# A fused layer norm, attention and gated linear layer on eight cores: the first gate sums and first output products read at the end of a slot, and bias rows, two normalizations and edge copies moved

## The chip, the cores and the metric

One Trainium2 chip, all 8 cores. Every core runs the same program on its own sequence of 1024 tokens; nothing is exchanged between cores. The time is device microseconds (us) of the slowest core, and of several runs the median counts.

## What is computed

```python
xn = layernorm(x)                        # x: 8 x 1024 x 512, one of the 8 per core
q, k, v = xn @ wq, xn @ wk, xn @ wv      # 32 query heads, 8 key/value heads of 16
q, k = rope(q), rope(k)
probs = softmax(causal(q @ k.T / 4))
s = (probs @ v) @ wo
g = silu(xn @ (weight * scale[:, None]).T + bias)
out = x + s * g
```

## The kernel before, in words

The 8 key/value heads times the 2 halves of the sequence are 16 steps. A step's score rectangle goes tile by tile of 128 keys; one such tile for four query heads is a slot z, 96 in all (FIRST holds the slot that each step begins with: 0, 4, ..., 32, 40, ..., 88). In each slot TensorE (PE) computes four score tiles ("ST", `scores`), ScalarE (ACT) takes the exponential of each into `probs`, and TensorE weighs the values with them two slots later ("PV", `weigh`). Between these, in an order written out beforehand (ORDER, built by `slot_ops`), TensorE does what other stages need:

- "A" pieces (`small`): score blocks of a later step, computed only so that VectorE (DVE) can take their maxima (L1007, a TENSOR_REDUCE into `mp`). ("A", 11, 4) is the fifth piece of step 11. GpSimd (POOL) splits a step's maxima into three bf16 parts ("S", `split_maxima`), TensorE turns them ("M", L912), ScalarE copies them, and SyncE (SP) sends them into `q_stack` ("MLOAD").
- "C" chunks (`chunk`): a quarter of a projection job. ("F", t) is the gate's linear layer of token tile t, ("W", t) the output product of a tile of the first half, ("WP", t) and ("WF", t) those of the second half, K, E, O and V the key, query and value projections.
- "T": transposes of the normalized tiles `xn` (L920).

TensorE's results lie in PSUM: three banks for scores, one for the weighted sums (`o_ps`), four in `pp` for all pieces and jobs. `place_banks` walks ORDER with assumed costs, guesses when each bank has been read, and gives each new piece the bank that it believes free the longest. BEFORE names the piece that held the bank ahead of it; TensorE waits until that one has been read (`wait_read`). Where the guess is too early, the piece waits. For a job that ends in slot z the planner frees its bank in slot z + 1, at a fraction REL_ACT = 0.33 or REL_DVE = 0.9 of that slot's operations.

Every engine runs its own fixed program. VectorE's is made by `run`: after each reduction of a slot it does one of the slot's side operations. Side operations that matter here: "Y" t adds the bias to the gate's sums in PSUM and writes `y_f` (L1087), which frees the bank of ("F", t); "W" t multiplies the output product with the gate (L1107), which frees the bank of ("W", t); both stand in the slot after the one in which their job ends, behind its first reduction. "NORM" t writes the normalized tile t into `xn[:, t % 2]` (L1038), so tile 6 needs tile 4's transposes done. "DT", "R" and "BT" turn and divide the weighted sums.

The prologue ahead of slot 0 computes the projections of the first half, the reductions of step 0, jobs ("F", 0) to ("F", 3) and six pieces of step 1. TensorE's order there is ... ("F", 1) chunk 3, ("A", 0, 3), ("A", 0, 4), ("F", 2) chunk 0, ..., ("M", 0), ("A", 1, 0), ("F", 3) chunk 2, ("A", 1, 1), ("A", 1, 2), ("A", 1, 3), ("F", 3) chunk 3, ("A", 1, 4), ("A", 1, 5), and then slot 0: ST, T 4, ("A", 1, 6), ST, T 5, ST, ("A", 1, 7), T 6, ST, ("A", 1, 8), T 7. ("F", 2) takes the bank of ("F", 0); T 4 takes that of ("A", 1, 3).

GpSimd's program at that point is G 0 (two `tensor_tensor`, L1304 and L1307), SPLIT 2 part 0 (L616), S 0, G 1, SPLIT 2 part 1, G 2, and then the masks of slot 0.

SyncE's queue holds the loads of x and weights, the scale rows (L749), and then, each waiting in turn, the stores of the key parts (STORE 0), their loads (KFIRST), the bias rows (BIAS, L699, 256 KB), the query loads (QLOAD), MLOAD 0, further stores, tables and QLOAD 4.

`KEDGE` copies the rows 96 to 127 of `k_stack` from a small table, for one or two heads (ScalarE, L1215); K_SPREAD says how many such copies a step has to wait for.

## Time and profile before

| | us |
|---|---|
| median of 3 runs (319.06 to 319.24) | 319.24 |
| the profiled execution, its own time | 318.76 |
| its span on the slowest core (core 1) | 316.7 |
| spans of the eight cores in it | 312.4 to 316.7 |
| busy: PE 302.3, DVE 238.7, ACT 208.5, POOL 132.4 | |

The span runs from the first to the last instruction of a core; 2.1 us of the profiled execution's time lie outside it. Busy time is the union of an engine's instructions. A matmul's end is modelled, so a TensorE that is "busy" need not be at its peak, and a wait shows as idle only as far as the matmuls before it have drained.

### The profile page before, as it was taken

Reading aid. Unit: us, or ns where it says so; the run is one execution under the profiler, and the core shown is the slowest. Engines: PE = TensorE matmul, PEld = TensorE weight load, DVE = VectorE, ACT = ScalarE, POOL = GpSimd, SP = SyncE. Lnnn points to the kernel's source line nnn. Section 1 sums busy time; section 2 is a strip of 40 time slices with the busy share of each in tenths; the row PEclk is TensorE's granted clock in tenths of the full one; section 3 lists DMA queues with packets and bytes.
Section 4 is the critical chain, followed back from the end, with each engine's and each line's share of the span. In section 5 each row is a group of like instructions: output and inputs, shape, how many; then the busy total and the mean of one; then the engine's idle time right before and its main releaser. Section 6 shows DMA issues by size and latency. Waiting matters only on the chain.

```text
span 316.7 us, 13895 instructions; the slowest of 8 cores (312.4 to 316.7 us)
## 1 busy us (share of the span) xinstructions
PE 302.3 (95%) x6063; PEld 180.9 (57%) x6063; DVE 238.7 (75%) x439; ACT 208.5 (66%) x451; POOL 132.4 (42%) x205
## 2 busy tenths in 40 slices
PE   7999998899999999999999999999999999999994
PEld 6956334476556765555657455556555555644560
DVE  3688678457998758888998867869999999920245
ACT  2153667556678748656686674766878887898950
POOL 5203878247567786435514133124122221212333
PEclk9999999999999999999999999999999999999998
DMA  7986663842133320830302004004020110000003
GB/s 167 319 286 146 121 137 94 160 96 55 50 61 96 92 73 24 192 95 5 85 4 55 2 4 121 4 3 120 5 55 2 29 31 7 2 4 2 3 2 132
DMA packets 16482, 23.30 MB, mean 74 GB/s; under 512 B 5230, under 2 KB 10278, under 8 KB 16294
## 3 DMA queue, kind: packets, MB, share of 16 engines
q1 hardware_dynamic: 15078, 20.64, 26.1%
q10 hardware_dynamic: 1344, 1.77, 1.8%
q8 instruction: 48, 0.79, 1.0%
q14 instruction: 12, 0.10, 0.1%
HBM read 16.18 MB, written 6.03 MB: 70 GB/s over the span
## 4 chain that ended last, share of the span: by engine, by line
PE 78%; DVE 9%; DMA 4%; ACT 4%; issue 3%; SPq 1%; POOL 1%; DVEq 0%; ACTq 0%; POOLq 0%
PE st L943 19%; PE pp L782 17%; PE o_ps L976 17%; PE pp L892 14%; DVE mp L1007 6%; ACT probs L1257 2%; PE pp L788 2%; PE pp L829 2%; PE pp L901 2%; DMA bias_bc<-bias 2%; DMA k_parts<-parts 2%; PE o_ps L986 1%; PE pp L920 1%; DVE y_f L1087 1%; PE pp L971 1%
## 5 line engine op out<-in xcount | busy, mean ns | idle before, releaser
L1257 ACT ACTIVATE probs<-st 128x512 f32<-128x512 f32 (+3 forms) x384 | 167.9, 492 | 65.4 <-PE st L943 63.0
L1007 DVE TENSOR_REDUCE mp<-pp 128x1 f32<-128x512 f32 (+10 forms) x297 | 172.3, 625 | 37.6 <-PE pp L901 25.9
L943 PE MATMUL st<-q_stack,k_stack 99*32 99x512 bf16 (+15 forms) x1536 | 131.6, 312 | 0.9 <-ACT probs L1257 0.6
L892 PE MATMUL pp<-k_stack,q_stack 96*32 96x512 bf16 (+15 forms) x1432 | 114.1, 312 | 1.9 <-DVE mp L1007 1.4
L1345 POOL TENSOR_SCALAR_AFFINE_SELECT probs<-probs 128x512 f32<-128x512 f32 x64 | 40.9, 638 | 104.1 <-ACT probs L1257 104.1
L976 PE MATMUL o_ps<-probs,v_ones 128*32 128x512 f32 (+3 forms) x704 | 78.3, 483 | 1.6 <-issue 1.6
L943 PEld LDWEIGHTS st<-q_stack,k_stack 99*32 99x32 bf16 x1536 | 56.4, 96 | 38.4 <-ACT probs L1257 15.9
L892 PEld LDWEIGHTS pp<-k_stack,q_stack 96*32 96x32 bf16 x1432 | 51.1, 95 | 40.0 <-issue 18.4
L901 PE MATMUL pp<-k_stack,q_stack 128*32 128x32 bf16 (+1 forms) x980 | 48.2, 186 | 0.7 <-issue 0.6
L901 PEld LDWEIGHTS pp<-k_stack,q_stack 128*32 128x32 bf16 x980 | 33.6, 97 | 14.9 <-issue 10.5
L782 PE MATMUL pp<-w_f,xn_T 128*32 128x512 f32 x256 | 33.5, 594 | 1.3 <-DVE y_f L1087 1.1
L782 PE MATMUL pp<-w_o,a_T 128*32 128x512 f32 x248 | 33.0, 592 | 0.0
L976 PEld LDWEIGHTS o_ps<-probs,v_ones 128*32 128x32 f32 x704 | 24.7, 109 | 8.2 <-issue 3.4
L1058 DVE STREAM_TRANSPOSE xn<-o_ps 128x512 f32<-128x512 f32 (+1 forms) x16 | 11.1, 691 | 17.3 <-PE o_ps L976 14.6
L782 PE MATMUL pp<-xn_T,w_qk 128*32 128x512 f32 x128 | 17.5, 593 | 0.0
L788 PE MATMUL pp<-xn_T,w_qk 128*128 128x128 f32 (+1 forms) x80 | 15.1, 342 | 0.2 <-ACT xn_T L1227 0.2
L1282 POOL CAST m_parts<-m_both 128x16 bf16<-128x16 f32 x8 | 1.6, 196 | 32.6 <-DVE m_both L1012 32.6
L1204 ACT CAST parts<-ev 128x1024 bf16<-128x1024 f32 (+1 forms) x12 | 10.6, 900 | 5.0 <-DVE ev L608 3.1
L788 PEld LDWEIGHTS pp<-xn_T,w_qk 128*128 128x128 f32 x80 | 10.5, 192 | 4.1 <-issue 3.8
L1227 ACT COPY xn_T<-pp 128x512 f32<-128x512 f32 x7 | 4.1, 584 | 10.8 <-PE pp L920 10.6
L782 PEld LDWEIGHTS pp<-w_o,a_T 128*32 128x32 f32 x248 | 9.1, 110 | 3.5 <-issue 1.8
L782 PEld LDWEIGHTS pp<-w_f,xn_T 128*32 128x32 f32 x256 | 7.5, 110 | 6.0 <-issue 3.0
(90 smaller groups left out, 267.8 us busy)
## 6 DMA issues: line engine op xcount, KB each, us to landing
q_stack<-q_parts SPq DMA_DIRECT2D x15, 192.0 KB, 3.9
q_parts<-parts SPq DMA_DIRECT2D x9, 256.0 KB, 4.4
x_t<-x SPq DMA_DIRECT2D x8, 256.0 KB, 6.8
q_stack<-q_parts SPq DMA_DIRECT2D x15, 128.0 KB, 3.7
out<-x_t SPq DMA_DIRECT2D x6, 256.0 KB, 2.3
w_qk<-wqk SPq DMA_DIRECT2D x5, 256.0 KB, 8.6
cos_sin<-rope_q SPq DMA_DIRECT2D x2, 512.0 KB, 7.0
w_f<-wf SPq DMA_DIRECT2D x1, 1024.0 KB, 12.2
```

The costliest lines, as they stand in the source:

```text
L782: mm = nc.tensor.matmul(to[rows, :], stationary[:, rows], moving, start=start, stop=stop)
L788: return nc.tensor.matmul(to, stationary, moving, start=start, stop=stop)
L829: mm = nc.tensor.matmul(pp[half * KROWS + j:half * KROWS + j + STRIP, bank, e * KCOLS:(e + 1) * KCOLS], w_qk[:, 4, i, e * KROWS + j:e * KR ...
L892: mm = nc.tensor.matmul(to[rows, 0:own], q_stack[0:DATA_ROWS, n % QBUF, mine], k_stack[0:DATA_ROWS, first // HALF, g, start:start + own], ...
L901: mm = nc.tensor.matmul(to[rows, own:width], q_stack[:, n % QBUF, mine], k_stack[:, first // HALF, g, None, last:last + STRIP].to_broadcas ...
L943: mm = nc.tensor.matmul(st[rows, unit % ST_BANKS, a[j]:b[j]], k_stack[0:ROWS, kt // HT, s % KV, keys_of_strip(kt, j)], q_stack[0:ROWS, s % ...
L976: mm = nc.tensor.matmul(o_ps[32 * h:32 * h + 32, first:first + n], v_ones[:, kt, s % KV, :], probs[:, z % PBUF, h, 0:n], start=(kt == 0), ...
L1007: nc.vector.tensor_reduce(mp[:, n % 2, 0 if edge else 1, block:block + count], got[:, 0:count * width].rearrange("p (b k) -> p b k", b=cou ...
L1058: nc.vector.transpose(o_t[:, n % 2, cols], sums_of(group(name))[:, cols]).then_inc(o_turned, 1)
L1204: nc.scalar.copy(parts[:, n % 2, part, :, cols], ev[:, n % 2, :, cols]).then_inc(part_copied[n], 1)
L1257: nc.scalar.activation(probs[:, z % PBUF, h, 0:n], st[:, unit % ST_BANKS, 0:n], ACT.Exp).then_inc(exp_done, 1)
L1345: nc.gpsimd.affine_select(out=probs[:, z % PBUF, :, own], in_=probs[:, z % PBUF, :, own], pattern=[[0, R], [-key, P]], compare_op=ALU.is_g ...
```

## The change

Seven edits:

1. "Y" of the tiles 4 to 7 and "W" of the tiles 0 to 3 move from the slot after the job's last chunk (behind its first reduction) to the end of the slot of the last chunk itself (the new list DVE_END, done after `run`). That is one reduction earlier in VectorE's program.
2. The planner frees the banks of these jobs at 0.3 of the next slot instead of 0.9 (REL_AT_END). With this, beside many pieces that only change the bank's number, ("A", 8, 14), ("A", 8, 23), ("A", 9, 6), ("A", 10, 24), ("A", 11, 11), ("A", 11, 25), ("A", 12, 13) and ("A", 9, 21) now take the bank of the job just ended, and the pieces after them one that was read earlier.
3. The bias rows are loaded ahead of the stores of the key parts.
4. The normalizations of the tiles 6 and 7 move from slot 0 (behind its first two reductions) into the prologue, behind ("A", 1, 1) and ("A", 1, 2).
5. These two are written to `a_T`, which is unused by then, so they don't wait for the transposes of the tiles 4 and 5; T 6 and T 7 read them there.
6. Edge copies: those of the heads 9 and 10 become one copy in slot 6, those of 11 and 12 one in slot 7; before they were single ones in the slots 6, 7, 10 and 11. Heads 8, 13, 14 and 15 stay.
7. K_SPREAD becomes a table that fits this.

```diff
@@ -129,6 +129,7 @@
 BT_SLOT = 4
 REL_ACT = 0.33
 REL_DVE = 0.9
+REL_AT_END = 0.3
 
 
 
@@ -288,7 +289,7 @@
                 free[b] = 1e9 if inside or o[2] < LAST_CHUNK[piece] else now + 3500
                 if inside and o[2] == LAST_CHUNK[piece]:
                     after = len(SLOTS[z + 1]) if z + 1 < NZ else 1
-                    at = int((REL_DVE if piece in DVE_JOBS else REL_ACT) * after)
+                    at = int((REL_AT_END if piece[0] in ("F", "W") else REL_DVE if piece in DVE_JOBS else REL_ACT) * after)
                     release.setdefault((z + 1, at), []).append(b)
             else:
                 vector = max(vector, now) + (columns_of_piece(UNITS[o[1]][o[2]]) if o[0] == "A" else 700)
@@ -300,7 +301,7 @@
 JOB_END = {o[1]: z for z, ops in enumerate(SLOTS) for o in ops if o[0] == "C"}
 
 
-ACT_SIDE, DVE_SIDE, POOL_SIDE, SP_SIDE = ({z: [] for z in range(NZ + 6)} for _ in range(4))
+ACT_SIDE, DVE_SIDE, DVE_END, POOL_SIDE, SP_SIDE = ({z: [] for z in range(NZ + 6)} for _ in range(5))
 TILE_JOBS = {0: (("K", 0),), 3: (("K", 1),)}
 for hf in range(2):
     for i in range(2):
@@ -333,7 +334,7 @@
 ACT_SIDE[JOB_END["V", 1] + 1].append(("EVAC", ("V", 1)))
 for t in range(HT, NT):
     z = JOB_END["F", t]
-    DVE_SIDE[z + 1].append(("Y", t))
+    DVE_END[z].append(("Y", t))
     tanh = TANH_LAST if t == WHOLE else z + 2
     ACT_SIDE[tanh].append(("TANH", t))
     (POOL_SIDE if t in POOL_GATES else DVE_SIDE)[tanh + 1].append(("G", t))
@@ -347,7 +348,7 @@
 for kind, tiles in (("W", range(HT)), ("WP", range(HT, WHOLE))):
     for t in tiles:
         z = JOB_END[kind, t]
-        DVE_SIDE[z + 1].append((kind, t))
+        (DVE_END[z] if kind == "W" else DVE_SIDE[z + 1]).append((kind, t))
         if t == WHOLE - 1:
 
             DVE_SIDE[z + 1].append(("ADD", t))
@@ -371,9 +372,10 @@
     SP_SIDE[STORE_SLOT[3] + 3 + 8 * half].append(("KLATE", half))
 
 
-K_SPREAD = [0, 2, 4, 6] + list(range(KV, 2 * KV))
-for g, z in zip(range(KV, 2 * KV), (5, 6, 7, 10, 11, 13, 14, 15)):
-    ACT_SIDE[z].append(("KEDGE", g, 1))
+K_SPREAD = {g: n for n, heads in enumerate(((0, 1), (2, 3), (4, 5), (6, 7), (8,), (9, 10), (11, 12), (13,), (14,), (15,)))
+            for g in heads}
+for g, count, z in ((8, 1, 5), (9, 2, 6), (11, 2, 7), (13, 1, 13), (14, 1, 14), (15, 1, 15)):
+    ACT_SIDE[z].append(("KEDGE", g, count))
 SPLITS = {s: 4 + s // KV for s in range(STEPS)}
 SPLIT_BASE = {s: sum(SPLITS[j] for j in range(s)) for s in range(STEPS)}
 
@@ -502,6 +504,10 @@
             b = BANK_OF[piece]
             return pp[:, b, :] if b < BANKS else st[:, b - BANKS, :]
 
+        def normal(t):
+
+            return xn[:, t % 2, :] if t < NT - 2 else a_T[:, t % 2, :]
+
         def sums_of(g):
 
             return o_ps if g == 0 else pp[:, BANK_OF["last sums"], :]
@@ -749,8 +755,8 @@
             sp.dma_start(scale_bc[:, :], wscale.rearrange("(a n) -> a n", a=1).to_broadcast([P, D])).then_inc(
                 wf_loaded, 16)
 
-            for name in ([("STORE", 0, 0), ("STORE", 0, 1), ("STORE", 0, 2), ("KFIRST", 0, (2,)),
-                          ("KFIRST", 0, (1,)), ("KFIRST", 0, (0,)), ("BIAS", 0), ("QLOAD", 1),
+            for name in ([("BIAS", 0), ("STORE", 0, 0), ("STORE", 0, 1), ("STORE", 0, 2), ("KFIRST", 0, (2,)),
+                          ("KFIRST", 0, (1,)), ("KFIRST", 0, (0,)), ("QLOAD", 1),
                           ("KLOAD", 0), ("QLOAD", 2), ("MLOAD", 0), ("QLOAD", 3),
                           ("STORE", 2, 0), ("STORE", 2, 1), ("STORE", 2, 2), ("TABLE", 1), ("QEDGE", 4), ("QLOAD", 4)]):
                 side(name)
@@ -871,7 +877,7 @@
                         if hf:
 
                             pe.wait_ge(k_late[g // HT], 48)
-                        pe.wait_ge(k_edge_spread, K_SPREAD.index(n - n % 2 if n < KV else n) + 1)
+                        pe.wait_ge(k_edge_spread, K_SPREAD[n] + 1)
                         pe.wait_ge(q_loaded[n % QBUF], 48 * (n // QBUF + 1))
                         if n % QBUF < Q_SPREAD:
                             pe.wait_ge(q_edge_spread[n % QBUF], 1)
@@ -917,7 +923,7 @@
                     pe.wait_ge(normed, n + 1)
                     streamed[:] = [max(streamed)] * len(streamed)
                     for c in range(NC):
-                        mm = nc.tensor.transpose(pp[:, bank, c * P:(c + 1) * P], xn[:, n % 2, c::NC], ident[:, :])
+                        mm = nc.tensor.transpose(pp[:, bank, c * P:(c + 1) * P], normal(n)[:, c::NC], ident[:, :])
                     mm.then_inc(turned if op in TURNED else sa_full, 1)
 
             def scores(z, h):
@@ -1033,9 +1039,9 @@
                 elif kind == "NORM":
 
                     dve.wait_ge(rstd_done, n + 1)
-                    if n >= 2:
+                    if 2 <= n < NT - 2:
                         wait_turned(dve, ("T", n - 2))
-                    nc.vector.tensor_scalar(xn[:, n % 2, :], x_t[:, n, :], mean_var[:, n, 0:1], rstd[:, n:n + 1],
+                    nc.vector.tensor_scalar(normal(n), x_t[:, n, :], mean_var[:, n, 0:1], rstd[:, n:n + 1],
                                             ALU.subtract, ALU.mult).then_inc(normed, 1)
                 elif kind == "SCALE":
                     if n == 0:
@@ -1141,12 +1147,12 @@
                 side(name)
             run(a_units(0)[:Y1_AT], [("Y", 0)])
             run(a_units(0)[Y1_AT:], [("Y", 1)])
-            run(a_units(1)[:EARLY_A], [("Y", 2)])
+            run(a_units(1)[:EARLY_A], [("Y", 2), ("NORM", 6), ("NORM", 7)])
             side(("Y", 3))
             for z in range(NZ):
-                first = [("NORM", 6), ("NORM", 7)] if z == 0 else []
-
-                run(SLOTS[z], sorted(first + DVE_SIDE[z], key=lambda n: n[0] not in ("Y", "W", "WP", "TURN")))
+                run(SLOTS[z], sorted(DVE_SIDE[z], key=lambda n: n[0] not in ("WP", "TURN")))
+                for name in DVE_END[z]:
+                    side(name)
             for name in DVE_SIDE[NZ]:
                 side(name)
             for g in range(len(GROUPS)):
```

## Rows read from the trace of the kernel before

**Rows 1.** page, part 1: busy us (share of the span) x instructions

```profile
PE 302.3 (95%) x6063; PEld 180.9 (57%) x6063; DVE 238.7 (75%) x439; ACT 208.5 (66%) x451; POOL 132.4 (42%) x205
```

**Rows 2.** spans and granted clock of the cores

```profile
core 1: 316.7 us, clock 0.996
core 2: 312.4 us, clock 1.000
```

**Rows 3.** waits of PE, core 1: us in total, times, longest

```profile
PE o_ps L976 <- issue: 1.6, 2, 1.5
PE pp L892 <- DVE mp L1007: 1.4, 3, 0.5
PE pp L782 <- DVE y_f L1087: 1.1, 1, 1.1
PE st L943 <- ACT probs L1257: 0.6, 2, 0.4
PE pp L920 <- DVE xn L1038: 0.4, 1, 0.4
```

**Rows 4.** timeline of SyncE's queue: start us, us, engine, line, what

```profile
10.26 0.70 SPq L749 DMA_DIRECT2D scale_bc<-scale  x1
23.69 4.23 SPq L644 DMA_DIRECT2D k_parts<-parts  x6
```

**Rows 5.** busy us by stretch: PE, PEld, DVE, ACT, POOL, PEclk, DMA, GB/s

```profile
23.00:24.00 1.00, 1.00 (x4) 0.48 (x3) 1.00 (x2) 0.62 (x1) 0.00 (x0) 1.00 0.10 25
28.00:30.00 2.00, 2.00 (x84) 2.00 (x80) 2.00 (x4) 0.70 (x2) 1.13 (x1) 1.00 0.96 274
59.00:62.00 3.00, 1.79 (x26) 0.62 (x19) 1.16 (x3) 0.87 (x2) 0.98 (x5) 1.00 0.93 149
```

**Rows 6.** timeline of PE, core 1; in brackets idle before and its releaser

```profile
48.11 0.19 PE L901 MATMUL pp<-k_stack,q_stack 128*32 128x64 bf16 x1 [0.61 <-issue]
51.56 0.39 PE L920 MATMUL pp<-ident,xn 128*128 128x128 f32 x1
56.28 0.29 PE L943 MATMUL st<-q_stack,k_stack 99*32 99x160 bf16 x4
62.26 0.63 PE L976 MATMUL o_ps<-probs,v_ones 128*32 128x512 f32 x3 [1.47 <-issue]
```

**Rows 7.** timeline of VectorE, core 1

```profile
33.04 1.93 DVE L1038 TENSOR_SCALAR xn<-x_t,mean_var,rstd 128x512 f32<-128x512 f32 x1
39.38 0.69 DVE L1087 TENSOR_TENSOR y_f<-pp,bias_bc 128x512 f32<-128x512 f32 x1 [2.10 <-DMA bias_bc<-bias]
49.63 2.10 DVE L1007 TENSOR_REDUCE mp<-pp 128x1 f32<-128x512 f32 x4
54.65 0.53 DVE L1038 TENSOR_SCALAR xn<-x_t,mean_var,rstd 128x512 f32<-128x512 f32 x1
```

**Rows 8.** timeline of GpSimd, core 1

```profile
32.31 2.38 POOL L567 TENSOR_TENSOR ev<-ev,cos_sin 128x1024 f32<-128x1024 f32 x1
49.28 2.13 POOL L616 TENSOR_TENSOR parts<-ev,parts 128x1024 bf16<-128x1024 f32 x1
51.38 1.28 POOL L1304 TENSOR_TENSOR gate<-gate,y_f 128x512 f32<-128x512 f32 x1
```

**Rows 9.** timeline of PE, core 6

```profile
52.55 0.75 PE L920 MATMUL pp<-ident,xn 128*128 128x128 f32 x4
56.90 0.29 PE L943 MATMUL st<-q_stack,k_stack 99*32 99x160 bf16 x4
```

**Rows 10.** timeline of ScalarE, core 1: the first moved edge copy

```profile
92.23 0.61 ACT L1215 COPY k_stack<-edges 32x512 bf16<-32x512 bf16 x1
```

**Rows 11.** timeline of VectorE and PE, core 1, in two transitions

```profile
145.81 0.40 PE L892 MATMUL pp<-k_stack,q_stack 96*32 96x512 bf16 x4 [0.55 <-DVE mp L1007]
...
190.40 1.29 DVE L1007 TENSOR_REDUCE mp<-pp 128x1 f32<-128x512 f32 x2 [0.63 <-PE pp L892]
191.28 0.40 PE L892 MATMUL pp<-k_stack,q_stack 96*32 96x288 bf16 x4
```

## The prediction

> **What bounds the kernel now.** I read five views: the page's busy shares, the spans of the cores, TensorE's waits, then the timelines around each wait, and the chain of waits for what lies between them. TensorE is busy 302.3 of 316.7 us [rows 1]; no other engine comes near, so time can only go where TensorE stands still or is made to. The clock is granted in full (0.996 and 1.000 in [rows 2], the level of 2.4 GHz). The cores differ by over 4 us although they run one program: 316.7 against 312.4 us [rows 2]. So part of the idle time is not in the program but in how DMAs land, and the slowest core counts. TensorE's waits on the slowest core [rows 3]: 1.1 us for `y_f`, which itself waits for the bias rows; 0.4 for a normalization; 1.4 in three waits for a reduction; 0.6 in two for an exponential; and 1.6 of "issue", stops that no semaphore explains. The change touches each of these five lines. The rest of the 14 us (2.1 before the first matmul, some 5 after the last) is not touched.
>
> **Bias rows (edit 3).** VectorE stands 2.10 us at "Y" 0 until the bias rows land at 39.4, and TensorE's ("F", 2) waits for its bank; the idle time is 1.1 us [rows 3, 7]. In the new place the load is issued behind the scale rows, at about 11.0 (the issue at 10.26 takes 0.70); SyncE's queue then has nothing to do until 23.69 [rows 4], so the 0.83 us of its issue delay nobody. Its 256 KB are the last of the initial loads. Those have all but drained by 23.0 (DMA share 0.10 in 23 to 24, 25 GB/s), and at the 274 GB/s of 28 to 30 they take 0.96 us [rows 5]: they land before 25, ahead of the first key store's data or beside it. "Y" 0 then follows its reduction at 37.3, and TensorE gains the 1.1 us, with what drained unseen 1.3 at most. If the cover were gone (the key chain late by the same 0.96), 0.25 to 0.96 would be lost again; I take nothing. The same 256 KB no longer run from 33 on, among the loads for which the next steps wait: about 0.9 us less in that queue.
>
> Behind it TensorE stops 0.61 us inside one group of matmuls, with no wait that could do it [rows 6]. I read it as code that arrives late behind those loads. If so its end comes only those 0.9 us earlier, not 1.3. So at ("A", 1, 1) core 1 has gained 0.9.
>
> **Normalizations 6 and 7 (edits 4, 5).** Removed: 0.4 us of waiting at T 6. Added: two VectorE operations ahead of the reduction of ("A", 1, 3), whose bank T 4 takes. What does one cost? With GpSimd idle 0.53 us, but 1.93 when it begins at 33.04 under a GpSimd operation that ends at 34.69, so 0.28 after that end [rows 7, 8]. The row is no accident: the normalizations 4 to 7 on all cores end that way whenever a `tensor_tensor` of GpSimd runs. The Trainium skill ("SBUF — State Buffer", "SBUF: two separate sides") has a rule that speaks against this edit: VectorE's two-port operations and GpSimd's hold their shared ports as an exclusive lock for a whole instruction, and the other one blocks. The trace agrees. Without it the two would be put down at 0.53 us each, and the sum would be that of the second rival; with it, it is the one below.
>
> What runs on GpSimd in the new place? Its chain hangs on the end of step 0's reductions, and that moves with ("F", 2) by 1.3 us: the split (L616) of 49.28 to 51.41 runs from 48.0 to 50.1, the first multiplication of G 2 (1.28 us) behind it [rows 8]. The first normalization is issued at 49.3, inside the split, and ends at 50.1 + 0.28 = 50.4. One reduction (four take 2.10 us [rows 7], so 0.53): 50.9. The second meets the multiplication, which the first has held up by some 0.25: it ends at 50.1 + 1.28 + 0.25 = 51.6, the normalization at 51.9. The next reduction is read at 52.4, and T 4 starts at 52.5. Before, it started at 51.56, and it could now have started at 50.7. From T 4 to the first scores of slot 1 took 56.28 - 51.56 = 4.72 us with the wait at T 6; on core 6, which had none, 56.90 - 52.55 = 4.35 [rows 6, 9]. So slot 1 begins at 52.5 + 4.35 = 56.9 against 56.28 [rows 6]: 0.6 later, in spite of the bias rows. Queued behind the two on VectorE are the reductions of step 1 and "Y" 3, for whose banks TensorE's pieces of slot 0 wait; by the same count none of them is later than T 4 makes it.
>
> **The stop after it.** At 62.26 ends a stop of 1.47 us (2.1 with what drained) inside a group of eight matmuls; the DMA engines are 0.93 busy in 59 to 62 [rows 5, 6]. Again I take late code, queued behind loads that are issued when MLOAD 0 lets them. MLOAD 0 comes 1.3 us earlier, TensorE 0.6 later, together 1.9: nearly all of the stop is covered. Its end moves from 62.26 to about 61.0, and from there on core 1 is 1.2 ahead, whatever the normalizations cost within 1.2. The other cores: on those without wait for bias rows, as core 2 at 312.4 [rows 2], the lock costs 2 to 3 us, which only brings them level with the slowest; cores 0 and 3 come out within 0.3 of core 1. So the slowest core gains 1.2. The Trainium skill ("Runtime: NRT & Kernel Launch", "Instruction fetch mechanics") says that an engine's sequencer fetches code by its own DMA queue in blocks of 16 KiB while it executes, "mostly hidden". Were it hidden here, the stop would not be of this kind, nothing would be won at it, and the time would be that of the first rival.
>
> **Edge copies (edits 6, 7).** On core 1 a copy of 0.61 us [rows 10] stands ahead of the exponentials of slot 11, and TensorE waits 0.4 us for the first of them [rows 3]. A second copy stands ahead of slot 12. Both go. The first wait goes with them, 0.4; the next, for an evacuated bank at 95.6, is mostly hidden and gives 0.1. In slots 6 and 7 a double copy is at most 0.61 longer than the single one; ScalarE waits for TensorE there between exponentials, and TensorE's next use of their bank comes later still, so nothing. Without that cover it would be 1.2. Sum: -0.5, bounds -0.65 and 0.
>
> **Reads at the end of the slot (edits 1, 2).** The chunk is always done by then, so no wait is added on VectorE; what is queued behind the moved read is the one reduction it overtakes, 0.6 us later. What the planner makes of it counts. A piece that takes the bank early now waits for the read itself. Worked for one: the reduction that starts at 190.40 is the first of two in 1.29, ends at 191.1, and "W" 1 (0.69, as "Y" 0 in [rows 7]) then ends at 191.7; ("A", 11, 11) started at 191.28 [rows 11] and will at 191.74: 0.46 lost. In the same way ("A", 8, 23) loses 0.29, ("A", 9, 6) 0.17, ("A", 10, 24) 0.11, ("A", 12, 13) 0.09; the other transitions have slack. Together 1.1. Won: ("A", 9, 7) waited 0.55 us [rows 11], ("A", 8, 25) 0.3 (of the 1.4 in three waits [rows 3]; the third, 0.5 at 86.7, is not touched), together 0.9. Six more pieces started just as their bank came free, without idle time; they are worth nothing to 0.44, and I take 0.4, since two of them started 0.15 later than such pieces do elsewhere. Sum: -0.2, bounds -0.6 and +0.3.
>
> **Sum.** -1.2 - 0.5 - 0.2 = -1.9 us. The profiled execution took 318.76, so 316.9; the median of the runs is 0.48 above it: 317.3.
>
> **Rivals.**
> - *The code comes late all the same.* The stop at 62 depends on when TensorE asks, or on the loads just ahead, and keeps its length. Then core 1 has +0.6 - 0.5 - 0.2 = -0.1: 319.1, no change. For it: I can't see the request, and such stops come and go between cores. Against: on cores where the loads are early the stop is missing.
> - *The lock costs less, the rest stays.* A normalization slips in between two GpSimd operations (on core 1 0.6 us are missing for that, on core 2 0.15), and no core's code is late. From 49.3 on, 0.53 + 0.53 + 0.53 + 0.53 with small overlaps puts T 4 at 51.3, so slot 1 starts at 51.3 + 4.35 = 55.65, 0.6 earlier, and the stop (1.5 to 2.1) is gone: -2.1 to -2.7, and -0.7 from the slots. From 319.24 that is 316.4 to 315.8, so 316.1.
> - *Slower.* The second normalization misses its turn and waits for both multiplications of G 2: 1.3 us more, T 4 at 53.8, slot 1 at 58.1, +1.9 at that point. Against this only what the stop gives back counts; from 1.3 us given back on, it's no longer slower. With 0.1 given back: +1.8 - 0.7 = +1.1, 320.3. For it: GpSimd's next instruction waits already when VectorE's arrives. Against: in each row I have, VectorE comes in right behind the operation that was running.
> - *The edits of the planner lose.* The six hidden starts are worth nothing and the waits come as computed: +0.3 instead of -0.2, 317.8. Part of the forecast's range.
>
> **How the numbers follow.** Forecast 0.50, between 316.4 and 318.4 by the bounds above; late code 0.22; cheap lock 0.14; slower 0.14. Two runs of this kernel can't be told apart within 0.2% (0.64 us). Faster by more: 0.50 less 0.03 for its upper edge, 0.14, and a quarter of the late code, 0.67. Within: 0.19. Slower: 0.14. The range leaves out a tenth on each side: 316.0 to 319.6.
>
> **What would show it.** Right: no wait of "Y" 0 for a DMA; ("F", 2) without idle; the two normalizations at about 49 to 52 us with 1 us or more each, a wait of TensorE for a reduction ahead of T 4; the spans of the cores closer together; no ScalarE wait near 92; waits of TensorE for `y_f` near 135 and 143 and for L1107 near 190, and none at ("A", 9, 7). Wrong: normalizations of 0.53 us, a stop of 1.5 us still at the first weighting, or key parts stored later than 23.7.

## The result, and the profile after

The change makes the kernel slower. In the measurement taken with the prediction the ratio to the kernel before is 1.0161, 95% interval [1.0102, 1.0219]; the profiled execution took 325.08 us, against the 317.3 that I had predicted. That figure rests on two executions of the changed kernel, 325.08 and 323.53 us. A second measurement, with six (below, "changed again"), gave 1.0088 [1.0052, 1.0123]. Executions in which the cores of one die were over 1% slower at a lower clock are left out of every comparison, before and after; one that this leaves out of the second measurement, at 324.81 us, looks like the other six, and with it the ratio would be about 1.010.

The page of the profile after, of its slowest core, and then the spans of two cores (these answer to [rows 1, 2]):

```profile
PE 305.3 (94%) x6063; PEld 182.3 (56%) x6063; DVE 238.4 (74%) x439; ACT 208.0 (64%) x449; POOL 131.9 (41%) x205
...
PEclk9999969699999999999999999999999999999999
```

```profile
core 4: 314.4 us, clock 0.991
core 5: 323.4 us, clock 0.977
```

The cores have drifted apart, 314.4 to 323.4 us where it was 312.4 to 316.7. TensorE is 3 us *busier* with the same 6063 instructions, and the strip of its granted clock has two slices of 6, which begin near 40 and 57 us. No such slice stood before. TensorE's waits on core 5 (these answer to [rows 3]):

```profile
PE st L907 <- DMA q_stack<-q_parts: 4.2, 1, 4.2
PE pp L898 <- DVE mp L1013: 2.3, 2, 1.7
...
PE pp L926 <- DVE mp L1013: 1.0, 1, 1.0
PE o_ps L982 <- issue: 0.7, 1, 0.7
```

The 1.1 us for `y_f` have gone. In their place stand 4.2 us for the first query load, and two waits for a reduction behind the moved normalizations (1.7 and 1.0). All three are stops of the first 60 us. I took the start of some pieces (their first matmul) from TensorE's timeline on all eight cores, in both kernels; from slot 22 on (about 125 us) all cores run alike.

| stretch of TensorE, us | before, 8 cores (mean) | after, 8 cores (mean) |
|---|---|---|
| ("F", 0) to ("A", 0, 0) | 5.2 to 5.5 (5.26) | 5.2 to 9.6 (6.65) |
| ("A", 0, 0) to ("F", 2) | 2.7 to 4.4 (3.32) | 2.7 to 5.0 (3.41) |
| ("M", 0) to ("A", 1, 1) | 1.4 to 3.4 (1.99) | 1.4 to 1.5 (1.40) |
| ("M", 0) to scores of slot 0 | 3.6 to 5.5 (4.19) | 5.5 on each (5.48) |
| scores of slot 0 to slot 1 | 4.7 to 5.7 (5.06) | 6.9 to 8.1 (7.19) |
| scores of slot 2 to slot 3 | 3.9 to 6.3 (5.00) | 3.9 on seven, 4.5 on one (3.99) |
| ("F", 0) to scores of slot 3 | 29.1 to 33.4 (31.3) | 32.7 to 40.2 (35.1) |
| scores of slot 11 to slot 13 | 6.2 (6.22) | 5.6 (5.60) |
| scores of slot 22 to the end | 192.1 to 192.3 (192.19) | 191.5 to 191.7 (191.56) |

The last two lines are the small gains: 0.62 us for the edge copies, 0.63 for the reads at the end of the slots. The rest is lost ahead of slot 3, by two mechanisms.

**The bias rows.** ScalarE's timeline on core 5 with its DMA queue (ACTq), first after, then before:

```profile
21.67 0.41 ACTq L650 DMA_DIRECT2D q_parts<-parts  x1
...
29.41 0.66 ACTq L684 DMA_DIRECT2D q_stack<-q_parts  x1
...
30.20 0.48 ACTq L650 DMA_DIRECT2D q_parts<-parts  x1
...
30.75 5.00 ACTq L684 DMA_DIRECT2D q_stack<-q_parts  x2
```

```profile
22.61 0.41 ACTq L644 DMA_DIRECT2D q_parts<-parts  x1
...
26.78 0.63 ACTq L678 DMA_DIRECT2D q_stack<-q_parts  x1
...
27.60 0.44 ACTq L644 DMA_DIRECT2D q_parts<-parts  x1
...
30.71 2.28 ACTq L678 DMA_DIRECT2D q_stack<-q_parts  x2
```

Read the second line of each. ScalarE may load the first part of the queries only when its first store has landed. Before, that store had landed at 24.9 and no longer held anything up at 26.78. Now it lands at 29.4, behind the bias rows, which land at 27.5. ScalarE works in order, so its third store is issued at 30.20 instead of 27.60, and the last part of the query load goes out at 35.4 instead of 32.5. It lands at 40.8; before, 35.6. TensorE stands:

```profile
41.01 0.30 PE L907 MATMUL st<-k_stack,q_stack 128*32 128x128 bf16 x4 [4.23 <-DMA q_stack<-q_parts]
...
57.98 0.27 PE L898 MATMUL pp<-k_stack,q_stack 96*32 96x192 bf16 x4 [1.73 <-DVE mp L1013]
...
59.59 1.13 PE L926 MATMUL pp<-ident,xn 128*128 128x128 f32 x4 [0.98 <-DVE mp L1013]
```

Over the eight cores the first store landed at 24.3 to 26.1 us before and at 26.7 to 29.4 after; the bias rows landed between 24.8 and 27.5.

**The normalizations.** Core 4 had no stop for the queries, so the second loss stands alone there. VectorE, then GpSimd, then TensorE (they answer to [rows 6 to 8]):

```profile
47.89 2.20 DVE L1044 TENSOR_SCALAR a_T<-x_t,mean_var,rstd 128x512 f32<-128x512 f32 x1
50.01 0.44 DVE L1013 TENSOR_REDUCE mp<-pp 128x1 f32<-128x288 f32 x1
50.38 1.12 DVE L1044 TENSOR_SCALAR a_T<-x_t,mean_var,rstd 128x512 f32<-128x512 f32 x1
```

```profile
47.68 2.13 POOL L622 TENSOR_TENSOR parts<-ev,parts 128x1024 bf16<-128x1024 f32 x1
49.77 1.45 POOL L1310 TENSOR_TENSOR gate<-gate,y_f 128x512 f32<-128x512 f32 x1
```

```profile
50.51 0.27 PE L898 MATMUL pp<-k_stack,q_stack 96*32 96x192 bf16 x4 [1.67 <-DVE mp L1013]
...
52.12 0.75 PE L926 MATMUL pp<-ident,xn 128*128 128x128 f32 x4 [0.98 <-DVE mp L1013]
...
53.53 1.13 PE L926 MATMUL pp<-ident,xn 128*128 128x128 f32 x4
```

The first normalization takes 2.20 us, to 50.09, 0.28 after the split's end at 49.81; the second 1.12, to 51.50, 0.28 after the multiplication's end at 51.22. Then look at the last two lines of TensorE: the same four transposes take 0.75 us at 52.12 and 1.13 at 53.53. The clock has changed between them. After the length of the stretch come five busy figures (PE, PEld, DVE, ACT, POOL); the number behind them is PEclk. Core 4 and then core 5:

```profile
50.00:52.00 2.00, 0.63 (x20) 0.33 (x20) 2.00 (x5) 0.60 (x1) 1.92 (x2) 1.00 0.68 192
52.00:54.00 2.00, 1.88 (x18) 1.27 (x19) 2.00 (x5) 0.95 (x2) 0.63 (x1) 0.76 1.03 328
54.00:56.00 2.00, 2.00 (x19) 1.20 (x18) 0.65 (x2) 1.38 (x3) 0.00 (x0) 0.50 0.94 262
```

```profile
36.00:38.00 2.00, 0.78 (x8) 0.00 (x0) 0.00 (x0) 1.98 (x2) 1.92 (x2) 1.00 0.88 149
38.00:40.00 2.00, 0.00 (x0) 0.00 (x0) 0.00 (x0) 2.00 (x2) 1.92 (x4) 0.73 0.95 142
40.00:42.00 2.00, 0.99 (x32) 0.64 (x36) 0.32 (x1) 1.10 (x2) 0.42 (x1) 0.50 1.02 169
42.00:44.00 2.00, 2.00 (x28) 0.82 (x24) 1.13 (x3) 1.00 (x2) 0.29 (x1) 0.50 0.70 135
```

On both cores TensorE first stood idle for most of a stretch; then the grant fell from 1.00 to 0.50, the level of 1.2 GHz, and it stayed there for several us in which TensorE had work. That is why TensorE is busier on the page. So these stops are paid for twice.

### The profile page after: what moved, and what is told of

The parts are those of the page before. It is cut to its first block, busy times and chain, and to the rows that moved or that the text cites. A ratio compares the mean times of both kernels' runs of the same rounds, so it can differ in the third digit from the quotient of the medians.

```text
span 323.4 us, 13891 instructions; the slowest of 8 cores (314.4 to 323.4 us)
## 1 busy us (share of the span) xinstructions
PE 305.3 (94%) x6063; PEld 182.3 (56%) x6063; DVE 238.4 (74%) x439; ACT 208.0 (64%) x449; POOL 131.9 (41%) x205
## 4 chain that ended last, share of the span: by engine, by line
PE 78%; DMA 8%; DVE 8%; issue 2%; ACT 2%; SPq 1%; POOL 0%; ACTq 0%; DVEq 0%
PE st L949 19%; PE pp L788 19%; PE o_ps L982 17%; PE pp L898 15%; DMA q_parts<-parts 4%; DVE mp L1013 3%; DMA x_t<-x 2%; PE pp L907 2%; DMA q_stack<-q_parts 2%; ACT probs L1263 2%; PE pp L926 2%; PE pp L835 1%; PE pp L977 1%; DVE a_T L1044 1%; PE pp L794 1%
## 5 line engine op out<-in xcount | busy, mean ns | idle before, releaser
L982 PE MATMUL o_ps<-probs,v_ones 128*32 128x512 f32 (+3 forms) x704 | 77.3, 483 | 0.7 <-issue 0.7
L907 PE MATMUL pp<-k_stack,q_stack 128*32 128x32 bf16 (+1 forms) x980 | 47.5, 187 | 0.3 <-issue 0.3
L788 PE MATMUL pp<-w_f,xn_T 128*32 128x512 f32 x256 | 35.2, 622 | 0.2 <-DVE mp L1013 0.2
L536 POOL TENSOR_TENSOR a_pair<-xn,r_sum 128x256 f32<-128x256 f32 x15 | 9.3, 620 | 3.9 <-DVE r_sum L1071 3.9
```

The lines of the kernel that those rows point to most:

```text
L536: queue.tensor_tensor(blocks(a_pair[:, pair % 2, :], cols)[:, :, side * HD:(side + 1) * HD], blocks(o_t[:, n % 2, :], cols)[:, :, 0:HD], r ...
L788: mm = nc.tensor.matmul(to[rows, :], stationary[:, rows], moving, start=start, stop=stop)
L907: mm = nc.tensor.matmul(to[rows, own:width], q_stack[:, n % QBUF, mine], k_stack[:, first // HALF, g, None, last:last + STRIP].to_broadcas ...
L982: mm = nc.tensor.matmul(o_ps[32 * h:32 * h + 32, first:first + n], v_ones[:, kt, s % KV, :], probs[:, z % PBUF, h, 0:n], start=(kt == 0), ...
```

## The experiments

All ran on chips where the kernel before ran between them; "cores" and "slowest" are the mean span of the eight cores and of the slowest one over the compared runs, less the same of the kernel before beside it. "Low clock" counts executions of a core with a mean granted clock under 0.99; in the compared runs of the kernel before there were 0 of 536.

| kernel | ratio [95% interval] | cores, us | slowest, us | low clock |
|---|---|---|---|---|
| bias rows alone | 1.0040 [1.0015, 1.0066] | +0.1 | +1.2 | 6 of 72 |
| normalizations alone | 1.0061 [1.0037, 1.0085] | +2.2 | +2.1 | 19 of 80 |
| changed, bias rows back | 1.0047 [1.0024, 1.0071] | +1.3 | +1.5 | 20 of 64 |
| changed, neither of the two | 0.9985 [0.9960, 1.0010] | -0.8 | -0.5 | 1 of 80 |
| normalizations early | 0.9948 [0.9922, 0.9975] | -0.9 | -1.7 | 0 of 64 |
| other buffer alone | 0.9990 [0.9960, 1.0020] | -0.1 | -0.3 | 0 of 80 |
| bias rows ahead of the keys | 1.0054 [1.0026, 1.0082] | +0.3 | +1.4 | 2 of 72 |
| bias rows first, next load held | 0.9960 [0.9932, 0.9988] | -1.0 | -1.2 | 0 of 80 |
| early and held | 0.9945 [0.9925, 0.9965] | -1.3 | -1.7 | 0 of 48 |
| early, first and held | 0.9940 [0.9914, 0.9965] | -1.6 | -2.1 | 0 of 40 |
| changed again | 1.0088 [1.0052, 1.0123] | +1.7 | +2.7 | 26 of 48 |
| changed, normalizations early | 0.9984 [0.9959, 1.0009] | -1.1 | -0.5 | 3 of 96 |

**Bias rows alone**

```
-            for name in ([("STORE", 0, 0), ("STORE", 0, 1), ("STORE", 0, 2), ("KFIRST", 0, (2,)),
-                          ("KFIRST", 0, (1,)), ("KFIRST", 0, (0,)), ("BIAS", 0), ("QLOAD", 1),
+            for name in ([("BIAS", 0), ("STORE", 0, 0), ("STORE", 0, 1), ("STORE", 0, 2), ("KFIRST", 0, (2,)),
+                          ("KFIRST", 0, (1,)), ("KFIRST", 0, (0,)), ("QLOAD", 1),
```

> The kernel before with one edit: the bias rows are issued behind the initial loads. Theory 1 (the 256 KB ride in the initial stream, so the scale rows, the stores of q_parts and the last piece of the first query load land later): on some cores TensorE stops 0.2 to 4 us before its first score, (A, 0, 0) begins more than 5.6 us after (F, 0) on at least two cores, and the slowest core takes 320 to 323 us. Rival (the late query loads of the changed kernel were chance, or came with other edits): (A, 0, 0) follows (F, 0) by 5.2 to 5.5 us on all eight cores, the wait for y_f is gone, and the time is 318.0 to 318.6 us.

Theory 1 holds: (A, 0, 0) came 9.06 and 8.36 us after (F, 0) on cores 1 and 4, 5.2 to 5.9 on the others, and the time rose by 0.4%. The mean core loses almost nothing (+0.1 us), since the wait for `y_f` and the stop ahead of ("A", 1, 1) are gone everywhere: ("M", 0) to ("A", 1, 1) is 1.36 to 1.47. What costs is that two cores of eight lose 3.9 and 3.2 us at once, and the slowest counts. TensorE's wait on core 1:

```profile
PE st L901 <- DMA q_stack<-q_parts: 3.7, 1, 3.7
```

Why at most 0.7 us on six cores and over 3 on two? ScalarE's last query part and SyncE's loads for step 1 race. Here is ScalarE's queue on core 1 and on core 3, which had no stop, and then SyncE's on the two. The first figure of a row of several loads is the issue of its first, the second runs to the end of the last issue:

```profile
31.64 4.69 ACTq L678 DMA_DIRECT2D q_stack<-q_parts  x2
```

```profile
30.14 4.19 ACTq L678 DMA_DIRECT2D q_stack<-q_parts  x2
```

```profile
32.92 3.37 SPq L678 DMA_DIRECT2D q_stack<-q_parts  x3
```

```profile
34.37 2.73 SPq L678 DMA_DIRECT2D q_stack<-q_parts  x3
```

On core 1 ScalarE's last part is out at 36.3, behind two loads of SyncE that began at 32.9, and lands 4.9 us after its issue began. On core 3 it is out at 34.33, just ahead of SyncE's at 34.37, and lands in 2.8. These two are the ends of a spread: on core 4, also behind two loads, it took 5.4 us, and on the six cores that had at most one load ahead 2.8 to 4.5. The Trainium skill ("DMA: Bandwidth & Descriptors", "Queues, rings and completion order") says that the two engines' queues are rings on the same 16 DMA engines, each of which takes packets from the rings in turn; the trace agrees as far as that this load lands later where two of the other queue's were out ahead of it, 4.9 and 5.4 against 2.8 to 4.5 us.

**Normalizations alone**

```
+        def normal(t):
+            return xn[:, t % 2, :] if t < NT - 2 else a_T[:, t % 2, :]
...
-                        mm = nc.tensor.transpose(pp[:, bank, c * P:(c + 1) * P], xn[:, n % 2, c::NC], ident[:, :])
+                        mm = nc.tensor.transpose(pp[:, bank, c * P:(c + 1) * P], normal(n)[:, c::NC], ident[:, :])
...
-                    if n >= 2:
+                    if 2 <= n < NT - 2:
...
-                    nc.vector.tensor_scalar(xn[:, n % 2, :], x_t[:, n, :], mean_var[:, n, 0:1], rstd[:, n:n + 1],
+                    nc.vector.tensor_scalar(normal(n), x_t[:, n, :], mean_var[:, n, 0:1], rstd[:, n:n + 1],
...
-            run(a_units(1)[:EARLY_A], [("Y", 2)])
+            run(a_units(1)[:EARLY_A], [("Y", 2), ("NORM", 6), ("NORM", 7)])
...
-                first = [("NORM", 6), ("NORM", 7)] if z == 0 else []
+                first = []
```

> The kernel before with one edit: normalizations 6 and 7 go into a_T and run among the reductions of step 1. Theory 2 (each normalization is held to the end of a GpSimd operation, the reductions behind it are late, TensorE stops for them at two places and then runs at a lower clock for a while): durations above 1 us for both, (A, 1, 1) to the first scores of slot 1 takes 10.5 to 11.2 us on all cores against 7.0 to 8.0 before, part of it given back by the stop at the first weighting; time 320 to 321.5 us. Rival (the delay only shows behind a stop for the bias or query rows, which shifts the normalizations onto the GpSimd operations): durations near 0.53 us, time within 0.5 us of 319.2.

It took 1.0061 of the time before, which put on 319.24 us is 321.2, within what theory 2 gave. ("NORM", 6) lasted 1.07 to 2.20 us and ("NORM", 7) 1.11 or 1.12 on all eight cores. ("A", 1, 1) to slot 1 was 8.5 to 12.1 us, so the band of 10.5 to 11.2 on all cores was wrong. The reason is instructive: from ("M", 0) to the scores of slot 0 *every* core takes 5.47 to 5.49 us, whether it had a stop ahead of ("A", 1, 1) or not. The chain on GpSimd now sets that time, and the stop ahead of ("A", 1, 1), 0 to 1.2 us here, only fills it. (I take that stop for late code; no run tests this.) So the cores that were early pay 1.9 us there and the latest one nothing.

The stretch from slot 0 to slot 1 has three values: 5.59 us on three cores, about 6.9 on three, 8.0 on two. The clock separates them. Cores 0 and 3:

```profile
54.00:56.00 2.00, 2.00 (x21) 1.20 (x17) 0.35 (x1) 1.42 (x3) 0.00 (x0) 0.50 0.98 286
```

```profile
54.00:56.00 2.00, 1.04 (x16) 0.79 (x16) 2.00 (x5) 0.85 (x2) 1.39 (x2) 1.00 0.72 187
```

Core 0 needed 8.00 us, core 3, with its clock at 1.00 all along, 5.59. The other cores agree: the grant stayed at 1.00 on all three with 5.59 us, fell to 0.50 on the three with about 6.9, and stayed there longer on the two with 8.0. What the halved clock costs is 1.3 or 2.4 us, about as much as the lock. Which core it strikes does not follow from the length of the stops alone: from ("A", 1, 1) to the scores of slot 0 core 1, which kept its clock, took 3.73 us, and core 4, which lost it, 3.06.

**Changed, bias rows back**

```
-            for name in ([("BIAS", 0), ("STORE", 0, 0), ("STORE", 0, 1), ("STORE", 0, 2), ("KFIRST", 0, (2,)),
-                          ("KFIRST", 0, (1,)), ("KFIRST", 0, (0,)), ("QLOAD", 1),
+            for name in ([("STORE", 0, 0), ("STORE", 0, 1), ("STORE", 0, 2), ("KFIRST", 0, (2,)),
+                          ("KFIRST", 0, (1,)), ("KFIRST", 0, (0,)), ("BIAS", 0), ("QLOAD", 1),
```

> The changed kernel with the bias rows at their old place in the queue, everything else as changed. If theory 1 and theory 2 both hold and add: the stop ahead of the first score is gone on all cores, the extra 3 to 4 us before the first scores of slot 1 remain; 319.5 to 320.5 us, spans of the cores within 4 us. If only the bias rows cost anything (rival): 317.5 to 318.5 us. If only the normalizations do: as the changed kernel, above 322 us.

No core stopped ahead of its first scores (5.2 to 5.5 us), as expected, and the loss before slot 1 stayed (5.6 to 8.0 between slots 0 and 1). The ratio, put on 319.24 us, gives 320.7: just above the 319.5 to 320.5 of "both hold and add" (the spans of the cores lay 6.2 us apart, not within 4), and between the two rivals (at most 318.5, at least 322).

**Changed, neither of the two**

```
-            for name in ([("BIAS", 0), ("STORE", 0, 0), ("STORE", 0, 1), ("STORE", 0, 2), ("KFIRST", 0, (2,)),
+            for name in ([("STORE", 0, 0), ("STORE", 0, 1), ("STORE", 0, 2), ("KFIRST", 0, (2,)),
...
-            run(a_units(1)[:EARLY_A], [("Y", 2), ("NORM", 6), ("NORM", 7)])
+            run(a_units(1)[:EARLY_A], [("Y", 2)])
...
+                first = [("NORM", 6), ("NORM", 7)] if z == 0 else []
-                run(SLOTS[z], sorted(DVE_SIDE[z], key=lambda n: n[0] not in ("WP", "TURN")))
+                run(SLOTS[z], sorted(first + DVE_SIDE[z], key=lambda n: n[0] not in ("WP", "TURN")))
```

(and `normal(n)` back to `xn`)

> The changed kernel with the bias rows and the normalizations both as before; only the edge copies and the reads at the end of the slots are changed. By the intervals between the slots in the changed kernel (edge copies 0.6 us shorter, slots with moved reads 0.6 us shorter in sum) the time is 318.0 us, 0.2 to 0.5 percent under the kernel before. Rival (those gains come only because TensorE reaches these slots later, with its supplies ahead): 319.0 to 319.5 us, no change.

The two late stretches kept their gains on all cores, slot 11 to 13 5.59 to 5.64 us and slot 22 to the end 191.57, so the rival falls by the trace. The ratio, 0.9985 [0.9960, 1.0010], falls short of the 0.2 to 0.5 percent forecast; it agrees with -0.5 us but can't tell it from nothing.

**Normalizations early.** The test of the lock itself: the same two operations, ahead of slot 0 and into the same buffer, but where GpSimd is idle. Bias rows at their old place.

```
-            run(a_units(0)[:Y1_AT], [("Y", 0)])
+            run(a_units(0)[:1], [("NORM", 6), ("NORM", 7), ("Y", 0)])
+            run(a_units(0)[1:Y1_AT], [])
...
-            run(a_units(1)[:EARLY_A], [("Y", 2), ("NORM", 6), ("NORM", 7)])
+            run(a_units(1)[:EARLY_A], [("Y", 2)])
```

> The changed kernel with the bias rows at their old place and the normalizations 6 and 7 moved further ahead, to where GpSimd has nothing to do: behind the first reduction of step 0, ahead of the first gate sum (about 38 to 39 us). If the cost of the moved normalizations is the lock with GpSimd (theory 2): both last 0.5 to 0.55 us, (A, 1, 1) to the scores of slot 1 takes 6.9 to 7.9 us again instead of 10, the granted clock stays at 1.0 between 50 and 62 us, and the time is that of the kernel with neither edit less 0.2 to 0.4 for the removed wait at T 6: a ratio of 0.997 to 0.999. Rival (what costs is the two additional VectorE operations, wherever they stand ahead of slot 0, or the other buffer): a ratio of 1.003 to 1.006, as with the normalizations at their new place.

The lock is confirmed. VectorE and GpSimd on core 1:

```profile
38.66 1.16 DVE L1044 TENSOR_SCALAR a_T<-x_t,mean_var,rstd 128x512 f32<-128x512 f32 x2
40.45 0.69 DVE L1093 TENSOR_TENSOR y_f<-pp,bias_bc 128x512 f32<-128x512 f32 x1 [0.63 <-DMA bias_bc<-bias]
```

```profile
38.03 1.21 POOL L1278 TENSOR_TENSOR rstd<-mean_var,minus_half 128x1 f32<-128x1 f32 x2
41.89 1.28 POOL L1311 TENSOR_TENSOR gate<-gate,y_f 128x512 f32<-128x512 f32 x1 [2.65 <-ACT gate L1239]
```

Two normalizations in 1.16 us, where the changed kernel needed 2.20 + 1.12, and still VectorE waits 0.63 us for the bias rows afterwards: they lie in a hole. ("A", 1, 1) to the scores of slot 0 is 2.20 us on all eight cores and slot 0 to slot 1 4.53 to 4.55, less than the best core before (4.65). The clock stays at full on all eight cores until the last matmuls; on core 1:

```profile
50.00:54.00 4.00, 3.83 (x75) 2.31 (x72) 3.90 (x8) 3.40 (x6) 3.92 (x4) 1.00 0.14 30
54.00:58.00 4.00, 3.96 (x105) 2.83 (x103) 2.32 (x5) 3.90 (x9) 1.73 (x2) 1.00 1.01 242
```

The ratio is 0.9948, better than the 0.997 to 0.999 that I had written down. The version with the normalizations at the change's place (1.0047, both against the kernel before beside them) is 1.0% away, 3.2 us, by the place of two operations alone. Not all of it is understood: the profile shows no gain from ("F", 0) to slot 3 (mean 31.7 us, before 31.3), as the stops without a semaphore around slot 2 are longer again (slot 1 to 3: 6.9 us on average, before 6.7).

**Other buffer alone.** As "normalizations alone", but both stay in slot 0.

```
+            return xn[:, t % 2, :] if t < NT - 2 else a_T[:, t % 2, :]
...
-                    if n >= 2:
+                    if 2 <= n < NT - 2:
```

> The kernel before with one edit: normalizations 6 and 7 stay in slot 0 but are written to a_T, so they don't wait for the transposes of tiles 4 and 5. If the wait at T 6 was worth its 0.4 us: that wait goes, and the time falls by 0.1 percent. Rival (without their wait they reach VectorE while GpSimd still multiplies at 51 to 54 us, last 0.9 to 1.9 us and delay the reductions of slot 0): 0.1 to 0.3 percent slower, with a wait for a reduction in slot 0.

Inconclusive: 0.9990 [0.9960, 1.0020]. ("NORM", 6) lasted 0.54 to 1.62 us over the cores, as it did before (0.54 to 1.61), and slot 0 to slot 1 took 5.11 us on average against 5.06. Removing the wait at T 6 by the buffer gives nothing that shows.

**Bias rows ahead of the keys**

```
-            for name in ([("STORE", 0, 0), ("STORE", 0, 1), ("STORE", 0, 2), ("KFIRST", 0, (2,)),
-                          ("KFIRST", 0, (1,)), ("KFIRST", 0, (0,)), ("BIAS", 0), ("QLOAD", 1),
+            for name in ([("STORE", 0, 0), ("STORE", 0, 1), ("STORE", 0, 2), ("BIAS", 0), ("KFIRST", 0, (2,)),
+                          ("KFIRST", 0, (1,)), ("KFIRST", 0, (0,)), ("QLOAD", 1),
```

> The kernel before with one edit: the bias rows are issued behind the three key stores, ahead of the three first key loads (some 5 us earlier than before, some 15 us later than in the changed kernel). Theory 1 as a matter of bytes ahead of the query loads: the 256 KB now compete with the stores and loads of 28 to 35 us, the last part of the first query load lands 1 to 3 us later, and stops ahead of the first scores appear on some cores, a ratio of 1.001 to 1.005. Rival (what hurts is only that the initial stream delays the first store of q_parts and with it ScalarE's queue): the first store lands at 24.9 us as before, no stop over 1 us ahead of the first scores, the wait for y_f is gone, and the ratio is 0.997 to 0.999.

The ratio, 1.0054, is just above the band of the first theory, and the rival is refuted: the first store landed at 24.8 to 25.7 us on all cores, as before, yet cores 3 and 7 started (A, 0, 0) 8.8 and 8.9 us after (F, 0), and seven of eight were later than any before. So the first store is not the only point where the chain is hit: on core 3 the third store now takes from 28.2 to 35.3. At both places that I tried ahead of the query load, the 256 KB cost.

**Bias rows first, next load held**

```
+                if name == ("QLOAD", 1):
+                    sp.wait_ge(q_loaded[0], 48)
                 side(name)
```

(with the edit of "bias rows alone")

> The kernel with the bias rows first (as the first experiment), and one wait more on SyncE: it issues the query loads of step 1 only once those of step 0 have landed. The stop ahead of the first scores was either about 0 to 0.9 or over 3 us, and over 3 where SyncE's loads of step 1 were issued ahead of ScalarE's last part of the load of step 0. If that order is the cause: no core starts (A, 0, 0) more than 6.5 us after (F, 0), the clock stays at 1.0, the wait for y_f is gone too, and the ratio is 0.996 to 1.000. Rival (the late landing comes from the late issue alone, since the store before it lands late): stops of 3 to 4 us remain on some cores, ratio 1.004 as in the first experiment or above, since the loads of step 1 are now late as well.

The ratio, 0.9960 [0.9932, 0.9988], is at the edge of the band forecast, and against 1.0040 without the wait it says that the order of the loads mattered. But the expectation that no core exceeds 6.5 us fell: cores 3 and 6 took 7.6 and 7.8. ScalarE's queue on core 3, then on core 0:

```profile
30.30 0.65 ACTq L678 DMA_DIRECT2D q_stack<-q_parts  x1
...
31.07 0.48 ACTq L644 DMA_DIRECT2D q_parts<-parts  x1
31.62 5.45 ACTq L678 DMA_DIRECT2D q_stack<-q_parts  x2
```

```profile
27.41 0.65 ACTq L678 DMA_DIRECT2D q_stack<-q_parts  x1
28.18 0.51 ACTq L644 DMA_DIRECT2D q_parts<-parts  x1
30.15 2.66 ACTq L678 DMA_DIRECT2D q_stack<-q_parts  x2
```

On core 3 the last part still goes out at 36.75 instead of 32.5, since the stores before it are late; but it lands in 2.0 us, at 38.8, not in 5. So both the late issue and the loads ahead play a part, and the wait takes away the second. Where neither strikes, ("A", 0, 0) to ("F", 2) is 2.73 us and ("M", 0) to ("A", 1, 1) 1.37 on all cores.

**Early and held; early, first and held.** The versions meant to beat both kernels: normalizations early, edge copies and reads as changed, the wait of the last experiment; the bias rows at their old place in the one, first in the other.

```
             for name in ([("STORE", 0, 0), ("STORE", 0, 1), ("STORE", 0, 2), ("KFIRST", 0, (2,)),
                           ("KFIRST", 0, (1,)), ("KFIRST", 0, (0,)), ("BIAS", 0), ("QLOAD", 1),
...
+                if name == ("QLOAD", 1):
+                    sp.wait_ge(q_loaded[0], 48)
...
+            run(a_units(0)[:1], [("NORM", 6), ("NORM", 7), ("Y", 0)])
+            run(a_units(0)[1:Y1_AT], [])
```

> Bias rows at their old place, edge copies and reads as changed, normalizations 6 and 7 ahead of the first gate sum, and SyncE issues the query loads of step 1 only when those of step 0 have landed. Two gains found one by one (0.5 percent for the early normalizations with the two kept edits, 0.4 percent in the run with the wait on SyncE) should add in part: the bias rows land about 37 us, since nothing is issued behind them, the wait for y_f shrinks to under 1 us, (A, 0, 0) follows (F, 0) by 5.2 to 6 us; ratio 0.991 to 0.994. Rival (the gain of the held loads came only from the bias rows having landed early, and here they don't): 0.994 to 0.996, as with the early normalizations alone.

> The same kernel, but with the bias rows first in SyncE's list as in the change. If the early bias rows still delay ScalarE's first store on some cores (landing at 30 instead of 25 to 27 us, two of eight cores 2.5 us late at the first scores): the slowest core is 1 to 1.5 us above the version with the bias rows at the old place, ratio 0.994 to 0.998, while the undisturbed cores are faster by 1 us. Rival (the freed wait for y_f outweighs it): ratio 0.989 to 0.993.

0.9945 [0.9925, 0.9965] and 0.9940 [0.9914, 0.9965]: both beat the kernel before, by 1.8 and 1.9 us, and neither can be told from the other or from "normalizations early". 0.9945 lies in the band of the rival, so the gain of the held load does not add to that of the early normalizations in a way that this shows. In the last one no core of the profile was late at its first scores (5.2 to 5.7 us), unlike what I expected; five runs are too few to say that it never happens.

**Changed again.** The changed kernel without any edit.

> The changed kernel, to put the whole change on the chip of the partial kernels. If the parts only add: bias rows +0.4, normalizations at their new place +0.6, edge copies and reads -0.15, so a ratio of 1.008 to 1.010. If they make each other worse (a core late by the bias rows loses the whole delay of the normalizations as well, and both halve the clock for some us): 1.011 to 1.018, as in the first measurement.

1.0088 is inside the band of simple addition. That the parts make each other worse, which the first figure, 1.0161 from two executions, had suggested, is not shown.

**Changed, normalizations early.** The edit of "normalizations early" on the changed kernel, bias rows first.

> The changed kernel with only the two normalizations put further ahead, bias rows first as changed. What is left to cost is the late query load: ratio 0.999 to 1.003, stops of 3 us or more ahead of the first scores on one to three cores, no granted clock below 1.0 after 50 us, no wait for a reduction ahead of T 4. If the normalizations weren't to blame (rival): within 0.003 of the ratio of the changed kernel run beside it.

0.9984, just below the band, against 1.0088 for the changed kernel beside it: 1.0% again for the place of the normalizations. The grant stayed at 1.00 after 50 us on all cores until the last matmuls. (A, 0, 0) was 2.9 us or more behind the 5.15 on four cores rather than one to three. With "normalizations early" (0.9948, on another chip) it gives about 0.4% for the bias rows, as measured alone.

## Why the prediction was wrong

I forecast -1.9 us and 317.3; it was +5.1 by the first ratio (0.0161 x 319.24) and +2.8 by the second. My range ended at 319.6. Two steps failed: the bias rows were taken to disturb nothing, and the sum had no term for the clock that falls behind the stops of the moved normalizations. By the steps of the prediction:

- **Bias rows.** The gain was right: no wait of "Y" 0, ("F", 2) without idle time, and the stop ahead of ("A", 1, 1) gone in full rather than in part. The failed sentence is that the rows "land before 25, ahead of the first key store's data". They landed at 24.8 to 27.5. I had priced them at the rate of another stretch, 274 GB/s, and on core 5 the DMA engines did not come near it in the stretches where I had expected them to land (the last three numbers are PEclk, the DMA engines' busy share and GB/s):

```profile
23.00:24.00 1.00, 1.00 (x4) 0.41 (x3) 0.96 (x3) 0.46 (x1) 0.00 (x0) 1.00 0.45 66
24.00:25.00 1.00, 1.00 (x4) 0.52 (x3) 1.00 (x2) 0.16 (x1) 0.00 (x0) 1.00 0.38 91
```

  And I had looked for the victim in SyncE's queue only. The key stores that I had watched went out as before, at 23.4 to 24.4 us (before 23.6 to 24.5), though the first landed at 26.1 to 27.8 instead of 25.8 to 26.7. The victim is ScalarE's first store, which goes out at 21 to 22 us and landed 4.5 us later than before on core 5. I had written what a lost cover would cost, 0.25 to 0.96, and took nothing; ("A", 0, 0) was up to 0.7 late on five cores of the profile and 2.9 to 4.4 on three, because a late store holds up ScalarE's whole list, and its last load then falls behind SyncE's next ones.
- **Normalizations 6 and 7.** The lock was sized right: I had 11.1 us from ("M", 0) to slot 1 (from 46.9, where it stood before, less the 1.1 gained, to 56.9), and the cores of the partial kernels that kept their clock took 5.48 + 5.59 = 11.07. The Trainium skill ("SBUF — State Buffer", "SBUF: two separate sides") calls this an exclusive lock for a whole instruction; the trace agrees, 2.20 us inside a GpSimd operation of 2.13 against 0.55 in the hole. What failed is that the sum had no term for the clock: it let the work behind the two waits (1.7 and 1.0 us) run as fast as before. In the changed kernel slot 1 began 12.3 to 13.6 us after ("M", 0), 1.3 to 2.5 more than my 11.1. The windows at PEclk 0.50 show where.
- **The stop after it.** Right as a fact: slot 2 to slot 3 took 3.91 to 3.92 us on seven cores, so the stop is covered, and the rival in which it keeps its length is refuted. But it gave back only 1.0 us on the mean core (3.99 against 5.00), where ("M", 0) to slot 1 had grown by 3.4 and ("F", 0) to ("A", 0, 0) by 1.4. The partial kernels agree that what counts is how late TensorE comes behind MLOAD 0: slot 2 to slot 3 took 4.17 and 4.19 us on average with the normalizations moved and the bias rows at their old place, and 4.98 with the bias rows alone, where both come earlier. That such a stop is late code stays my reading; no run tests it. My sentence that the fast cores are merely brought level with the slowest fell with that.
- **Edge copies.** -0.5 predicted, -0.62 measured between slots 11 and 13 on all cores.
- **Reads at the end of the slot.** -0.2 predicted, -0.63 measured from slot 22 on. That lies just outside my bound of -0.6, and the mis-sized term is the loss. Of the waits that I had named, the one for `y_f` near 143 did not come, the one near 135 was 0.11 us, and the one for `gate` near 190 was 0.18. By stretches of slots the mean core lost 0.50 us (24 to 26 and 44 to 48) where I had 1.1, and won 1.1 where I had 1.3. The rival in which the planner's edits lose is refuted.
- **The rivals.** The one on the slower side had the sign, not the mechanism: no normalization waited for both multiplications; ("NORM", 7) took 1.11 or 1.12 us on every core. The cheap lock is refuted, ("NORM", 6) took 2.17 to 2.28 us. The band that I gave the forecast, 316.4 to 318.4, is a little wider than my bounds for the edge copies and the reads add up to, 316.8 to 318.3; nothing hangs on it.

What stays open: why the first measurement gave 1.0161 and the second 1.0088 (its executions took 319.6 to 324.8 us, and the two of the first lie at the upper end of that), which cores lose the clock at equal stops, and which of the eight cores is hit by the late query load in a given run.

## What to carry to other kernels

Before a load is moved into a stretch, list the issues of *all* queues that are in flight there, and follow what the victim's engine does in order behind it; spare bandwidth a few us later is no cover. A stop of TensorE can have a second price, the work after it at half the clock (here after one of 4 us, and on some cores after 1.7 and 1.0 close together), so a sum over idle times alone is too small. And with eight cores the tail counts: the bias rows cost the mean core 0.1 us and the kernel 1.2.

A VectorE operation that locks with GpSimd belongs in a hole of GpSimd's timeline: the same two operations, moved 10 us, were worth 3 us.

## What the runs showed of the hardware that I had not expected

- On core 4 of the changed kernel TensorE was busy for 0.63 of the 2 us from 50 on; then its grant went from 1.00 to 0.50 in 54 to 56, with work throughout. In the normalizations' experiment that was worth 1.3 or 2.4 us, and three of eight cores with much the same stops kept 1.00. A single such fall also occurs without the change: with neither of the two edits the grant fell on cores 3 and 5, near 49 and 43 us, and their mean clocks were still 0.995 and 0.992. So the 0 of 536 for the kernel before says that longer or repeated falls are missing there, not that none happens.
- The last part of the same query load landed in 2.0 to 3.8 us where the other queue's query loads were held back (eight cores), in 2.8 to 4.5 where at most one of them was out ahead (bias rows alone, six cores), and in 4.9 and 5.4 behind two (cores 1 and 4).
- A stop of TensorE without a semaphore and a locked VectorE don't add: with the normalizations alone ("M", 0) to slot 0 took 5.48 us on all cores, with stops of 0 to 1.2 us inside it.
